# Graph 0's first three heads flipped by VectorE, the adjacency load moved in the queue, and three slots shifted

## What was changed

Heads 0 to 2 of graph 0 are treated as those of the later graphs: blocks on VectorE and transfers in place of twelve TensorE flips and twelve ScalarE copies. In turn 1, `head_values` and what follows it (headsT, tanh, residual) go from one slot to the next, slot 7 for the values; the centring of x1 goes to slot 11 in every turn, from slot 12 (13 in turn 1). The second statistics go from slot 6 to 5. On GpSimd, `cap` comes right after the split of head 1, ahead of the inverse deviations and the split of head 2. In the SyncE queue the adjacency load of graph g+2 comes right after the first two f2 loads, ahead of x, xT and head 0's blocks. In turn 16, TensorE does 40 transposes of the identity before the x1 transposes; nothing reads their result.

```diff
@@ -50,7 +50,7 @@
 HEADS = 8
 NEXT_HEAD = 3
 SECOND = 1
-SECOND_LATER, LAST_LATER = 0, -3
+SECOND_LATER, LAST_LATER = 1, -3
 
 
 DENSE_LOGITS = {0: 0, 1: 1, 2: 2, 3: 3}
@@ -65,9 +65,9 @@
 HEAD_SCALE = 2
 TANH = 9
 RESIDUAL = 9
-CENTRE = 12
+CENTRE = 11
 BIAS_V = 19
-LATE_STATS2, END_LATE_STATS2 = 6, 3
+LATE_STATS2, END_LATE_STATS2 = 5, 3
 END_STATS2 = {12: ("o3", (0, 1, 2, 3))}
 LAST_STATS2 = {5: ("o0", (0,)), 6: ("o1", (1,)), 7: ("o3", (2, 3))}
 LATE_OUT, END_LATE_OUT, WRITE_OUT = 12, 4, 16
@@ -79,6 +79,7 @@
 BIG = 2.0 ** 126
 EPS = 1e-5
 FOLD_STEPS = 6
+SPARE = 40
 
 
 
@@ -140,7 +141,7 @@
             self.read_no[name] = self.read_end[place]
             self.read_end[place] += 1
         self.base = before.base + NB * before.dense + H * NB * before.heads if before else 0
-        self.moved = MOVED if 0 < g < GRAPHS - 1 else ()
+        self.moved = MOVED if 0 <= g < GRAPHS - 1 else ()
         self.moved_turns = before.moved_turns + bool(before.moved) if before else 0
         self.flip_base = before.flip_base + before.dense_flips + (H * before.heads - len(before.moved)) * NB if before else 0
         self.block_base = before.block_base + NB * (before.dense_moved + len(before.moved)) if before else 0
@@ -163,7 +164,7 @@
 
     def copies_first(self, s):
 
-        return self.dense_moved if s < NB else bool(self.moved) and s == SLOTS - 1
+        return self.dense_moved if s < NB else bool(self.moved) and self.prev and s == SLOTS - 1
 
     def is_moved(self, s):
 
@@ -417,7 +418,8 @@
             def move_head_0(t):
 
                 sp.wait_ge(s_blocks, t.block_no(FIRST_MOVED + NB))
-                sp.wait_ge(s_value, t.g)
+                if t.prev:
+                    sp.wait_ge(s_value, t.g)
                 sp.nop(nofuse=True)
                 for k, a in itertools.product(range(QS), range(QS)):
                     c = (a + k) % QS
@@ -477,6 +480,10 @@
                     sp.nop(nofuse=True)
                     load_f2(t, 0)
                     load_f2(t, 1)
+                if g + 2 < GRAPHS:
+                    sp.wait_ge(s_cap, g + 1)
+                    sp.nop(nofuse=True)
+                    load_adj(g + 2)
 
                 if t.dense_moved and not t.next:
                     move_dense(t)
@@ -495,10 +502,6 @@
                     move_head_0(t)
                 if t.next:
                     load_f2(t, 3)
-                if g + 2 < GRAPHS:
-                    sp.wait_ge(s_cap, g + 1)
-                    sp.nop(nofuse=True)
-                    load_adj(g + 2)
                 if t.moved:
                     move_pair(t)
                 for graph in [g - 3] * t.late_out + [g - 2] * t.own_out:
@@ -580,6 +583,13 @@
                 for b in range(NB):
                     mm = nc.tensor.transpose(headsT[:, b * P:(b + 1) * P], headsT_sb[:, b * P:(b + 1) * P], ident[:])
                 mm.then_inc(s_heads, 1)
+
+            def spare_transposes(t):
+
+                into, place = bank(t, "x1t"), t.place["x1t"]
+                pe.wait_ge(s_read[place], t.read_no["x1t"])
+                for _ in range(SPARE):
+                    nc.tensor.transpose(into[:, 0:P], ident[:], ident[:])
 
             def side_job(t, name):
                 xT_now = xT_sb[t.p if name[:5] == "first" else 1 - t.p]
@@ -664,6 +674,8 @@
                         flip_tile(t, r)
                     if s == VALUES + t.later and t.prev:
                         head_values(t)
+                    if t.job.get(s) == "x1t" and not t.heads:
+                        spare_transposes(t)
                     if s in t.job:
                         side_job(t, t.job[s])
                     if s == HEADS + t.later and t.prev:
@@ -864,7 +876,7 @@
                         dve.wait_ge(s_moved_dense, moves(t.dense_moves))
                 elif h == 0:
                     into = turned_0
-                    if i == 0:
+                    if i == 0 and t.prev:
                         dve.wait_ge(s_value, t.g)
                 else:
                     into = turned[:, :, :, h - PAIR[0], :]
@@ -1046,7 +1058,7 @@
                         if due(g - 1):
                             dve.wait_ge(s_x1, g - 1)
                         row_stats(chain, stats, mean_var, s_stats, g, range(NB))
-                    if s == CENTRE + (t.later + 1 if g == SECOND else 0) and t.prev:
+                    if s == CENTRE and t.prev:
                         dve.wait_ge(s_rstd, g)
                         if t.before.dense:
                             dve.wait_ge(*read(t.before, "of"))
@@ -1123,18 +1135,6 @@
                 g, q = t.g, 1 - t.p
                 if t.heads:
                     split(t, 1)
-                if t.late_out:
-
-                    inverse_std(mean_var2, var_eps2, rstd2, s_stats2, s_eps2, s_rstd2, g - 2, centre2)
-                if t.heads:
-                    split(t, 2)
-                if t.prev:
-
-                    inverse_std(mean_var, var_eps, rstd, s_stats, s_eps, s_rstd, g)
-                if t.own_out:
-
-                    inverse_std(mean_var2, var_eps2, rstd2, s_stats2, s_eps2, s_rstd2, g - 1, centre2)
-                if t.heads:
                     if g == 0:
                         for b in range(NB):
                             pool.wait_ge(s_adj_first[b], 16)
@@ -1145,6 +1145,18 @@
                     pool.nop(nofuse=True)
                     nc.gpsimd.tensor_scalar(cap[t.p][:], adj_sb[t.p][:], 2 * NEG_PENALTY, -NEG_PENALTY, ALU.mult,
                                             ALU.add).then_inc(s_cap, 1)
+                if t.late_out:
+
+                    inverse_std(mean_var2, var_eps2, rstd2, s_stats2, s_eps2, s_rstd2, g - 2, centre2)
+                if t.heads:
+                    split(t, 2)
+                if t.prev:
+
+                    inverse_std(mean_var, var_eps, rstd, s_stats, s_eps, s_rstd, g)
+                if t.own_out:
+
+                    inverse_std(mean_var2, var_eps2, rstd2, s_stats2, s_eps2, s_rstd2, g - 1, centre2)
+                if t.heads:
                     split(t, 3)
                 if g == 0:
                     bias_skip(t, 0, ("first_sp0", "first_sp1"))
```

## What the kernel has to compute

```python
# layer 0, for each graph (512 nodes) and each of 4 heads (32 wide)
row_zero = all(adj == 0, axis=-1);  adj = where(row_zero, 1e-6, adj)
support = x @ weight
w = leaky_relu(f1 + f2, 0.2)                    # 512x512
masked = w @ adj                                # 512x512, the large product
attn = softmax(where(masked != 0, masked, -inf));  attn = where(masked != 0, attn, 0)
x = layernorm(x + tanh(attn @ support + bias + x @ proj_w.T + proj_b))
# layer 1
q, k, v = relu(x @ Wq.T + bq), relu(x @ Wk.T + bk), relu(x @ Wv.T + bv)
h = clip((q @ k.T) * adj, 0, 9e13) - 9e15 * (1 - adj)
x = layernorm(x + softmax(h) @ v)
```

## Where the time went without the edit

| | |
|---|---|
| median of three runs | 890.37 us |
| the profiled execution's own time | 887.17 us |
| its span in the trace | 885.4 us |
| mean granted TensorE clock | 0.969 |
| TensorE busy | 813.4 us (92%) |
| VectorE busy | 691.0 us (78%) |
| ScalarE busy | 618.7 us (70%) |
| GpSimd busy | 571.9 us (65%) |
| DMA, mean | 120 GB/s |

### Profiler output for the unedited kernel

The page is one execution under the profiler, slowest core; times in us unless marked ns, Lnnn a source line. Parts: engine busy times, 40 slices in busy tenths (PEclk is TensorE's granted clock), DMA queues, the critical chain, the costliest instruction groups (busy, mean ns, idle before and its releaser), DMA issues. The chain is left out here.

```text
span 885.4 us, 13919 instructions
## 1 busy us (share of the span) xinstructions
PE 813.4 (92%) x3904; PEld 569.8 (64%) x3904; DVE 691.0 (78%) x1678; ACT 618.7 (70%) x1342; POOL 571.9 (65%) x450
## 2 busy tenths in 40 slices
PE   5999999799898999979997999969999799999975
PEld 3876667476575767647675676736767476776743
DVE  4668879599696989949897698858989598897654
ACT  5786676578676687847878578666777569687644
POOL 3886578386674959639595576937677396768120
PEclk9999899899999999989999899989999899999988
DMA  4233724736446474554647364474734746452000
GB/s 148 60 73 76 173 69 109 194 92 169 105 129 161 108 181 111 139 127 129 166 113 191 74 171 117 107 196 85 188 92 125 181 104 177 109 145 60 13 12 25
DMA packets 95597, 106.39 MB, mean 120 GB/s; under 512 B 13472, under 2 KB 63776, under 8 KB 95520
## 3 DMA queue, kind: packets, MB, share of 16 engines
q1 hardware_dynamic: 95088, 104.91, 47.5%
q10 hardware_dynamic: 432, 0.59, 0.2%
HBM read 41.55 MB, written 5.18 MB: 53 GB/s over the span
## 5 line engine op out<-in xcount | busy, mean ns | idle before, releaser
L527 PE MATMUL score<-adj_r,w_hi 128*128 128x512 f32 x1024 | 313.5, 428 | 0.1
L723 ACT ACTIVATE neg_h<-neg_h,neg_max 128x512 f32<-128x512 f32 x256 | 184.5, 721 | 177.3 <-DVE neg_max L854 176.9
L1088 POOL TENSOR_TENSOR w_lo<-w,w_hi 128x1024 fp32r<-128x1024 f32 x126 | 300.9, 2388 | 10.3
L527 PE MATMUL score<-adj_r,w_lo 128*128 128x512 f32 x1024 | 276.9, 392 | 0.8 <-DVE w_lo L905 0.8
L527 PEld LDWEIGHTS score<-adj_r,w_hi 128*128 128x128 f32 x1024 | 184.8, 190 | 68.0 <-issue 35.9
L527 PEld LDWEIGHTS score<-adj_r,w_lo 128*128 128x128 f32 x1024 | 192.7, 188 | 44.5 <-DVE w_lo L905 1.7
L845 DVE TENSOR_SCALAR zero_pen<-score 128x512 bf16<-128x512 f32 x256 | 175.0, 683 | 52.4 <-PE score L527 52.3
L1081 POOL CAST w_hi<-w 128x1024 fp32r<-128x1024 f32 x126 | 131.3, 1042 | 115.6 <-ACT w L759 92.1
L759 ACT ACTIVATE w<-f_all,f,row_scale 128x512 f32<-128x512 f32 x252 | 200.9, 805 | 0.0
L854 DVE CUSTOM_DVE_ANT_0 neg_h<-score,zero_pen 128x512 f32<-128x512 f32 x256 | 169.2, 661 | 7.9 <-DVE zero_pen L845 0.2
L1103 POOL TENSOR_SCALAR var_eps<-mean_var 128x4 f32<-128x4 f32 x32 | 7.6, 239 | 163.6 <-DVE mean_var L930 162.6
(11 more groups left out here) (116 smaller groups left out, 981.6 us busy)
## 6 DMA issues: line engine op xcount, KB each, us to landing
pairT<-turned SPq DMA_DIRECT2D x224, 128.0 KB, 5.7
adj_sb<-in_adj SPq DMA_DIRECT2D x15, 1024.0 KB, 13.6
f_all<-f_rows_dram SPq DMA_DIRECT2D x60, 256.0 KB, 9.5
probT<-probT SPq DMA_DIRECT2D x224, 64.0 KB, 3.0
probT<-turned_dense SPq DMA_DIRECT2D x224, 64.0 KB, 2.0
xT_sb<-in_xT SPq DMA_DIRECT2D x16, 256.0 KB, 10.2
x_sb<-in_x SPq DMA_DIRECT2D x16, 256.0 KB, 5.5
out<-out_sb SPq DMA_DIRECT2D x16, 256.0 KB, 4.8
```

What stands on the lines that cost most here:

```text
L527: mm = nc.tensor.matmul(score[s % RING][:], part[:, b, i * P:(i + 1) * P], adj_r[t.p][:, b, :], start=(part is w_hi[k] and b == 0), stop=( ...
L723: op = nc.scalar.activation(prob[s % RING][:], neg_h[s % RING][:], ACT.Exp, scale=-1.0, bias=neg_max[t.p][:, i, h:h + 1], accum_out=sums[t ...
L1088: nc.gpsimd.tensor_tensor(w_lo[h % 2][:, part, :], w[h % 2][:, part, :], w_hi[h % 2][:, part, :].bitcast(F32), ALU.subtract).then_inc(s_lo, 1)
```

## Expected

The prediction took TensorE to bound the kernel, busy for 813 us of the 885 us span. Its terms 44 + 5 - 3 + 2 + 3 = 51 us, taken from 890, gave 839 us, range 822 to 866.

## On the chip

Run time went down by 0.76%.

The change makes the kernel 0.8% faster: 879.38 us (median of 20 runs, 873.85 to 886.26) against 886.55 us (20 runs, 881.36 to 891.84), a ratio of 0.9924 with a 95% interval of 0.9898 to 0.9949. The profiled execution after took 873.85 us, the fastest of its twenty, and its span is 872.1 us; its trace is therefore about 6 us better than a usual run, and differences of a few us against it are not safe. The clock of TensorE is 0.982 on the mean instead of 0.969.

A forecast was written before the change was run, and what follows sets the result against it.

The forecast's parts named there:

- What the waits were worth: TensorE's waits for the blocks of heads 1 and 2: eight of 4.7 us, each with 2.7 us of clock loss, about 59 us.
- The failed step: Adjacency load issued some 21 us earlier, off the pair's transfers: three quarters of the 59 us back, 44 us.
- Graph 0's part: Turns 0 and 1: perhaps 3 us of new wait for the pair by slot 7, 2 us gained from twelve flips less.
- Turn 1's x1: Turn 1: 3.5 us of wait and about 3.4 us of clock; centring two slots earlier removes most, 5 us.
- The tail: Turn 16: spare transposes fill the 5.0 us wait and keep the clock up for x1, q, k and v, 3 us.
- The rival named in the prediction: Load delays head 0's blocks and the pair; all 14 turns wait, six more at 7.4 us, about 925 us; slower: 0.04.

## Review

### Why the prediction was wrong

The prediction was 839 us (822 to 866), a gain of 51 us from 890; against the kernel before the change gained 7.2 us, to 879.38 us.

**The main cause.** The waits of TensorE for the pair, the blocks of heads 1 and 2, came from the 256 KB reload of head 3's f2 rows in front of them in the SyncE queue, and the change leaves that reload in front. While it runs, the DMA engines move some 50 GB/s with a share of about 0.3, whatever is issued behind it. So it was in the kernel before, where the reload was issued at 147.1 us, the 1 MB adjacency load at 147.7 and the pair from 149.0 on, and only after 153.5 us the rate rose to 234 GB/s (us, TensorE busy, granted clock, DMA share, GB/s):

```profile
147.00:153.50 6.50, 6.50 (x33) 1.00 0.28 51
```

In turn 3 of the changed kernel it is the same: 52 GB/s and 0.27 for 5.4 us after the pair's first issue, then 264 GB/s. With this reload put behind the pair, and nothing else changed in the kernel before, the kernel takes 836.65 us against 883.26 (ratio 0.9466, 0.9443 to 0.9488), and the waits fall from 37.4 to 0.9 us. The same edit takes the changed kernel from 879.38 to 847.68 us. With the reload behind the pair the rest of the change adds nothing: 839.22 us with it (without graph 0's part), 836.65 without.

**What the waits were worth was sized about rightly.** I had put eight waits of 4.7 us and the half clock after each at 59 us. With the reload behind the pair, the thirteen middle turns of the kernel before went from 681.4 to 630.5 us: 51 us were there to be had, 37 of idle time and 14 of matmuls at a lower clock.

**The failed step: "The 5 us that the load takes from the pair's transfers is about the size of the wait, so I expect three quarters of the 59 us back, 44 us".** I looked at the large transfer right ahead of the pair and not at the small one ahead of both. The 1 MB load was landing in 13.6 us because it, too, stood behind the reload; in the run with the reload behind the pair it landed in 6.1. (The 5 us were also those of one turn: the pair's issues took from 10.0 to 15.4 us in the kernel before.) In its new place the load stands behind two other f2 reloads and lands later still, in the median. The page before, then the page after:

```profile
adj_sb<-in_adj SPq DMA_DIRECT2D x15, 1024.0 KB, 13.6
adj_sb<-in_adj SPq DMA_DIRECT2D x15, 1024.0 KB, 17.3
```

Moving the adjacency load, with GpSimd's cap earlier and nothing else, gave about 16 us of the 51 in the middle turns (681.4 to 665.0) and 867.68 us in all. In the trace of the changed kernel, its fastest run, the middle turns gained 19.3 us, 11.6 of them from less idle time and 7.7 from matmuls at a higher clock.

What remains is that the pair now comes right behind the reload. After a turn's values the pair is issued as early as before, 35 us in the median of turns 2 to 14, but head 0's blocks start at 21.8 us instead of 18.0 and the reload behind them at 33.7 instead of 30.8. How far the pair is behind the reload goes with the wait, turn by turn: in the kernel before, the seven waits of 2.9 to 7.4 us follow a distance of 1.2 to 4.8 us, and after 6.4 to 7.4 us the wait is at most 0.3. In the changed kernel the distance is 0.6 to 2.7 us in eleven of the thirteen turns, and all eleven wait, 0.7 to 4.0 us. Leaving out the adjacency loads of graphs 2 to 15 brought it to 3.1 to 4.8 us in these turns, now with no 1 MB load in between, and of the waits 1.6 us were left, 0.9 for graph 0's pair and 0.6 in turn 15.

**Graph 0's part was taken as a loss of 1 us (3 lost to a wait, 2 won on TensorE) and cost 9 to 10.** With graph 0's heads back on TensorE and turn 1's values in slot 6, the changed kernel takes 869.11 us, and turn 2's values start 10.3 us earlier. The trace of the changed kernel shows the pieces, here in windows (us, TensorE busy, granted clock, DMA share, GB/s). TensorE waits 2.8 us for xT, whose load stands behind the moved adjacency load, and 5.5 us for graph 0's pair, and pays in clock after each:

```profile
50.00:53.70 3.70, 0.90 (x4) 0.91 0.86 202
53.70:60.00 6.30, 6.26 (x25) 0.51 0.43 99
60.00:67.20 7.20, 7.19 (x36) 1.00 0.73 187
67.20:72.70 5.50, 0.00 (x0) 0.77 0.72 176
72.70:80.00 7.30, 7.30 (x39) 0.71 0.37 30
```

The two stretches with hardly any work, 50 to 53.7 and 67.2 to 72.7, are the waits; after the first the granted clock is 0.51 for 6.3 us, after the second 0.71 for 7.3 us. VectorE stands still for 12.5 us until those values are done, since its next block transposes write to a buffer that they read. At 99.2 us TensorE waits 3.2 us for GpSimd's w_lo. This last wait does not come from the late pair: with the f2 reload behind the pair, graph 0's pair came without a wait and the one for w_lo was still 3.1 us, 24 us after the values. With graph 0's part undone it was 1.0 us; which edit of that part makes it was not tried. I had counted the wait for the pair alone, without its clock, without xT and without GpSimd.

**Turn 1's x1 (5 us expected of the earlier centring).** The wait of 3.5 us is gone, but graph 0's part ate it in the changed kernel. With that part undone it shows: from turn 1's values to turn 2's 46.0 us instead of 50.6. But the queue order with the earlier cap already gives 46.8, with 2.4 us of that wait left, so only 0.8 us of the 4.6 is left for the centring.

**The tail (3 us expected, about 1.4 measured).** The 40 spare transposes do keep the clock at 1.00 up to 856 us, and the stretch of q, k and v takes 10.35 us instead of 11.62. The last stretch hides it in this trace: it has a clock of 0.79 and takes 16.1 us, where the trace before has 0.86 and 14.7. That is not the work of the transposes, since it varies in both kinds of kernel: 14.4 to 16.1 us in the five traces with them, 14.7 to 16.4 in the three without. From turn 16's values to the end, with a short last stretch it is 39.0 to 39.2 us with the transposes and 40.5 without, with a long one 40.6 and 42.2.

**A loss that I had not counted.** In every run with the earlier centring and statistics TensorE waits twelve times 0.6 us for the copy of f_rows; the three traces without them, the kernel before, the queue order alone and the reload's edit alone, have no such wait. The shifts are in the changed kernel with both other edits (839.22 us) and not in the fastest run (836.65 us), whose intervals overlap. Which of the two shifts does it was not tried.

**The rival named in the prediction**, that the load ahead of head 0's blocks delays them and the pair so that all turns wait, was right in that the blocks came later and 13 turns waited, and wrong on the pair, which was issued as early as before and met the reload. It was wrong in size: but for graph 0's, the waits are 1.8 us each, too short for much loss of clock.

### What to carry to other kernels

Look at what a queue moves, not only at when it issues: here a stretch with transfers pending and a DMA share of a quarter was one slow transfer, and what was issued behind it on the same queue waited, whatever its size. Put such a transfer behind the one that an engine is about to wait for; here that is two lines and 5.3%, where moving the large load gave 1.9%. Before crediting a transfer with the delay behind it, look at what stands ahead of it too. And when a wait at a turn's start is traded for a slot, count what else hangs on that slot: the late values held VectorE for 12.5 us.

### What the runs showed of the hardware

- The 256 KB reload, which spreads 512-byte rows from DRAM over 128 partitions, moved at 51 to 53 GB/s with a DMA share of 0.27 to 0.30. Head 0's and the pair's blocks between partitions, and the 1 MB load, moved at 191 to 337 GB/s with shares of 0.83 to 1.04.
- A share of 0.27 is near that of four of sixteen engines, 0.25; the trace does not name the engines, so this is open. The Trainium skill, "DMA: Bandwidth & Descriptors", section "Why a DMA increments its semaphore by 16 and not by 1", says that the number of engines that share a transfer follows from the slowest dimension of its access patterns; no run here changed the reload's pattern to test it.
- While the pair's transfers were pending behind the reload on the same queue, the share stayed at 0.27: they did not fill it up. With the reload ahead, the pair's landing took 6.3 us in the median of the changed kernel, with it behind, 2.4 us. The Trainium skill, "DMA: Bandwidth & Descriptors", section "Queues, rings and completion order", says that each DMA engine takes up the descriptors of one queue in their order; the delayed start of the pair agrees with that, though not by itself with a share that leaves engines idle.
- Sixteen issues of the pair's blocks back to back took 10.0 us, 0.63 us each, also while the share was 0.27; with the kernel before they took 10.0 to 15.4 us, and the five longest, from 13.5 us up, came in the turns where they followed the reload by 2 us or less, with the 1 MB load in between.
